# A graph-attention block: counting and projection in one event order, and the maxima of three heads moved into the projection

## The diff under test

- Turns and units stand in one list of events with a common ring of four banks. Four groups of the count stand ahead of it; units of head 0 begin after six turns; a unit carries two or three groups, every second turn one.
- In every fourth group DVE also makes the destination one-hots (as equalities rather than signs), so that its piece is added in one operation instead of two. ACT leaves those groups out.
- The loads are reordered (weights first, x in parts); the first head's low weight half is subtracted by POOL instead of DVE.
- The maxima of heads 0 and 1 are taken beside units 3 to 9 of head 2, those of head 2 beside units 2 to 9 of head 3. `edge_maxima` is left with head 3 in layer 1, and with the one head in layer 2.
- DVE reads the turned mask in PSUM; ACT no longer copies it.
- The row of scores, and in layer 2 the two rows of offsets, are stored to device memory, four bytes to a node, and loaded again spread over the partitions, where PE matmuls and ACT copies did it.

```diff
+                          self.table[0:TILE_E, g, 1, :].unsqueeze(2).to_broadcast([TILE_E, GROUP, P]), ALU.is_equal)
+        for j in range(GROUP):
+
+            ins = dve.tensor_scalar(self.key_slot(g * GROUP + j)[:, 0:KEYS], self.iota[0:TILE_E, 0:KEYS],
+                                    self.table[0:TILE_E, g, 0, j:j + 1], -0.5, ALU.add, ALU.is_equal)
+        ins.then_inc(self.dve_onehots, 1)
 
     def act_keys(self, act, g):
+        if self.by_dve(g):
+            return
...
-        dve.scalar_tensor_tensor(out=upper, in0=windows(bank[:, 1:KEYS + 1]), scalar=0.5, in1=piece, op0=ALU.mult,
-                                 op1=ALU.add).then_inc(self.differed, 1)
-        dve.wait_ge(self.differed, g + 1)
-        dve.scalar_tensor_tensor(out=piece, in0=windows(bank[:, 0:KEYS]), scalar=-0.5, in1=upper, op0=ALU.mult,
-                                 op1=ALU.add).then_inc(self.added, 1)
+        if self.by_dve(g):
+            dve.tensor_tensor(piece, windows(bank[:, 0:KEYS]), piece, ALU.add).then_inc(self.added, 1)
+        else:
+            dve.scalar_tensor_tensor(out=upper, in0=windows(bank[:, 1:KEYS + 1]), scalar=0.5, in1=piece, op0=ALU.mult,
+                                     op1=ALU.add).then_inc(self.differed, 1)
+            dve.wait_ge(self.differed, self.stepped(g) + 1)
+            dve.scalar_tensor_tensor(out=piece, in0=windows(bank[:, 0:KEYS]), scalar=-0.5, in1=upper, op0=ALU.mult,
+                                     op1=ALU.add).then_inc(self.added, 1)
...
+def store_column(nc, eng, column, dram, sem):
+
+    full = (NT - 1) * P
+    with nc.allow_non_contiguous_dma(reason="one number of a node per partition and tile"):
+        eng.dma_start(dram[0:1, 0:full].rearrange("o (t p) -> p (o t)", p=P), column[:, 0:NT - 1]).then_inc(sem, 16)
+        eng.dma_start(dram[0:1, full:N].rearrange("o (t p) -> p (o t)", p=LAST), column[0:LAST, NT - 1:NT]).then_inc(sem, 16)
...
+    LEAD_GROUPS = 4
+    SPLIT_AT = (8, 5, 5)
...
+    unit_of = lambda j, t: ("unit", j, t)
+    events = [("turn", n) for n in range(DC)]
+    for t in range(8):
+        events.append(unit_of(0, t))
+        first = DC + 2 * (t if t < 3 else t - 1)
+        if t != 3 and first < len(turns):
+            events += [("turn", n) for n in range(first, min(first + 2, len(turns)))]
+    events += [unit_of(*divmod(n, NT)) for n in range(8, heads * NT)]
+    assert len(events) == len(turns) + heads * NT == len(set(events))
+    at = {event: e for e, event in enumerate(events)}
+    groups = [[] for _ in events]
+    waiting = list(range(LEAD_GROUPS, GROUPS_E))
+    for e, event in enumerate(events):
+        take = 2 + event[2] % 2 if event[0] == "unit" else 1 - event[1] % 2
+        groups[e], waiting = waiting[0:take], waiting[take:]
+    counted_at = 1 + max(e for e in range(len(events)) if groups[e])
...
+    maxima = [[] for _ in events]
+    tiles = list(range(NT))
+    for t, take in zip(range(3, NT), (1, 1, 1, 1, 2, 2, 2)):
+        maxima[at[unit_of(2, t)]] = [("mask", 0, 2, i) for i in tiles[0:take]]
+        tiles = tiles[take:]
+    tiles = list(range(NT))
+    for t, take in zip(range(2, NT), (1, 1, 1, 1, 1, 1, 2, 2)):
+        maxima[at[unit_of(3, t)]] = [("mask", 2, 1, i) for i in tiles[0:take]]
+        tiles = tiles[take:]
...
+            for j in range(heads - 1):
+                sp.wait_ge(event_done, at[unit_of(j, NT - 1)] + 1)
+                store_column(nc, sp, attention[:, :, j], spread_dram[j:j + 1, :], row_stored[j])
+                if j < 2:
+                    sp.wait_ge(count.counted, 1)
+                else:
+                    sp.wait_ge(w_lo_ready, heads)
+                sp.wait_ge(row_stored[j], 32)
+                sp.dma_start(spread_of[j], spread_dram[j:j + 1, :].rearrange("o (a b) -> o a b", a=5)
+                             .to_broadcast([P, 5, FIVE])).then_inc(row_spread[j], 16)
...
+            pool.wait_ge(w_scaled, 1)
+            for k in range(kc):
+                ins = pool.tensor_tensor(w_lo(0)[:, k, :], w32[:, k, :], w_hi(0)[:, k, :], ALU.subtract)
+            ins.then_inc(w_lo_ready, 1)
...
+            def make_mask(m):
+
+                _, first, k, t = jobs[m]
+                if m == 0:
+                    act.wait_ge(count.counted, 1)
+                if m >= 2:
+
+                    act.wait_ge(job_product, m - 1)
+                act.activation(mask_t[:, m % 2, :, 0:rows(t)], s.CT[:, :, t * P:t * P + rows(t)], ACT.Relu,
+                               scale=NO_EDGE, bias=barrier[:, 0:1]).then_inc(mask_made, 1)
...
+            for e in range(len(events)):
+                if e + 1 < len(events):
+                    for g in groups[e + 1]:
+                        count.act_keys(act, g)
+                event(e)
+                for job in maxima[e + 1] if e + 1 < len(events) else ():
+                    make_mask(number[job])
...
+            def take_maxima(m, e):
+                _, first, k, t = jobs[m]
+                r = rows(t)
+                dve.wait_ge(event_done, e + 1)
+                dve.wait_ge(job_product, m + 1)
+                if t == 0:
+                    for j in range(first, first + k):
+                        dve.wait_ge(row_spread[j], 16)
+                for j in range(first, first + k):
+                    taken = maxima_to(m) - k + j - first
+                    if taken >= 1:
+
+                        dve.wait_ge(maximum_taken, taken)
+                    five = lambda ap: ap.rearrange("p (a b) -> p a b", a=5)
+                    ins = dve.tensor_tensor_reduce(out=five(junk[0:r, 0:N]), in0=spread_of[j][0:r, :, :],
+                                                   in1=five(job_banks(m).bitcast(BF16)[0:r, 0:N]), scale=1.0,
+                                                   scalar=NO_EDGE * 2, op0=ALU.subtract, op1=ALU.max,
+                                                   accum_out=greatest[0:r, t, j:j + 1])
+                    ins.then_inc(maximum_taken, 1)
+                dve.wait_ge(maximum_taken, maxima_to(m))
+                dve.nop().then_inc(mask_done, 1)
...
+                for c in range(NT):
+                    ins = pe.transpose(out[0:rows(t), c * P:(c + 1) * P], mask_t[:, m % 2, c, 0:rows(t)],
+                                       s.ident_bf[:, :])
+                ins.then_inc(job_product, 1)
...
+        @block.sync
+        def _(sp):
+            store_column(nc, sp, attention[:, :, first], spread_dram[first:heads, :], row_stored)
+            sp.wait_ge(row_stored, 32)
+            sp.dma_start(att_b[:, 0:N], spread_dram[first:heads, :].to_broadcast([P, N])).then_inc(row_spread, 16)
+            if offsets_b is not None:
+                sp.wait_ge(rest_ready, 2)
+                for i in range(2):
+                    store_column(nc, sp, rest[:, :, i], spread_dram[i:i + 1, :], rest_stored[i])
+                for i in range(2):
+                    sp.wait_ge(rest_stored[i], 32)
+                    sp.dma_start(offsets_b[:, i, 0:N], spread_dram[i:i + 1, :].to_broadcast([P, N])
+                                 ).then_inc(offsets_spread, 16)
+                sp.wait_ge(offsets_spread, 32)
...
-                dve.wait_ge(mask_copied, t + 1)
-                for j in range(heads):
-                    r = rows(t)
-                    dve.wait_ge(spread_copied, 3 * (j + 1))
-                    ins = dve.tensor_tensor_reduce(out=shifted[0:r, :], in0=mask[0:r, t % 2, :], in1=att_b[0:r, j, :],
-                                                   scale=1.0, scalar=NO_EDGE * 2, op0=ALU.add, op1=ALU.max,
-                                                   accum_out=greatest[0:r, t, j:j + 1])
-                    link(ins)
-                dve.nop().then_inc(tile_done, 1)
+                dve.wait_ge(mask_turned, t + 1)
+                r = rows(t)
+                dve.wait_ge(row_spread, 16)
+                if t >= 1:
+
+                    dve.wait_ge(tile_done, t)
+                dve.tensor_tensor_reduce(out=shifted[0:r, 0:N], in0=att_b[0:r, 0:N],
+                                         in1=mask_banks(s, t)[0:r, 0:N], scale=1.0, scalar=NO_EDGE * 2,
+                                         op0=ALU.subtract, op1=ALU.max, accum_out=greatest[0:r, t, first:heads]
+                                         ).then_inc(tile_done, 1)
+            dve.wait_ge(tile_done, NT)
...
-                act.activation(mask[0:r, t % 2, 0:1024], lead[0:r, :], ACT.Copy, scale=NO_EDGE)
-                act.activation(mask[0:r, t % 2, 1024:NPAD], tail[0:r, 0:NPAD - 1024], ACT.Copy, scale=NO_EDGE
-                               ).then_inc(mask_copied, 1)
...
-            if offsets_b is not None:
-                act.wait_ge(offsets_spread, 1)
-                for i in range(2):
-                    for g in range(3):
-                        act.activation(offsets_b[:, i, g * 512:g * 512 + width[g]],
-                                       s.ps[[0, 1, 2, 5, 6, 7][3 * i + g]][:, 0:width[g]], ACT.Copy)
```

(246 more changed lines are left out.)

161 lines of the change are left out of this document (68 added, 93 removed).

## The computation

```python
def _gat_layer(x, src, dst, W, a_src, a_dst, bias, concat):
    h = (x @ W).reshape(N, H, C)          # layer 1: H=4, C=512; layer 2: H=1, C=768
    al_s = jnp.einsum('nhc,hc->nh', h, a_src)
    al_d = jnp.einsum('nhc,hc->nh', h, a_dst)
    e = jax.nn.leaky_relu(al_s[src] + al_d[dst], 0.2)
    m = jax.ops.segment_max(e, dst, num_segments=N)
    ex = jnp.exp(e - m[dst])
    ...
```

## Baseline

| | |
|---|---|
| time, median of 3 runs | 2191.75 us (2189.44 to 2194.76) |
| profiled execution: time / span | 2190.95 / 2189.2 us |
| busy share of the span: PE / DVE / ACT / POOL | 80% / 60% / 51% / 30% |
| mean granted TensorE clock | 0.891 |

### Profiler output for the unedited kernel

One profiled execution on the slowest core, in us unless ns is written; L12 is line 12 of the kernel. 1 busy time (PEld: TensorE's weight loads), 2 busy tenths in 40 slices (PEclk: granted clock), 3 DMA queues, 4 the chain that ended last, 5 costly groups with the idle time before them and its releaser, 6 DMA issues. The chain is left out here.

```text
span 2189.2 us, 31569 instructions
## 1 busy us (share of the span) xinstructions
PE 1761.3 (80%) x11538; PEld 986.8 (45%) x11539; DVE 1304.8 (60%) x2268; ACT 1113.9 (51%) x2007; POOL 646.0 (30%) x725
## 2 busy tenths in 40 slices
PE   4899952999997899579649898989899974348992
PEld 2455421555554466345325444445454442325661
DVE  8577557877774311386356768676857545636324
ACT  4888143877773200364414666666666912435430
POOL 6696000533341000042201424242424502420003
PEclk9799955999999899589779999999999987569996
DMA  3011000011001611031240000000000012178436
GB/s 120 34 39 40 1 0 22 12 34 34 32 32 62 209 40 34 1 107 44 95 134 23 23 1 23 1 22 1 8 1 1 1 44 80 45 270 284 156 110 232
DMA packets 78568, 134.26 MB, mean 61 GB/s; under 512 B 10598, under 2 KB 49766, under 8 KB 78416
## 3 DMA queue, kind: packets, MB, share of 16 engines
q1 hardware_dynamic: 72432, 105.84, 14.3%
q0 software_dynamic: 5984, 26.39, 3.6%
HBM read 85.37 MB, written 46.83 MB: 60 GB/s over the span
## 5 line engine op out<-in xcount | busy, mean ns | idle before, releaser
L1947 POOL TENSOR_TENSOR a_p_lo<-a_work,a_p_hi 128x416 f16<-128x416 f32 (+3 forms) x220 | 216.7, 1009 | 437.4 <-ACT a_p_hi L2013 437.4
L1140 POOL TENSOR_TENSOR x<-g_work,g_p_hi 128x416 f16<-128x416 f32 (+1 forms) x120 | 122.3, 1039 | 336.1 <-ACT g_p_hi L1134 335.3
L2059 DVE TENSOR_REDUCE a_maxima<-bank 128x1 f32<-128x418 f32 (+3 forms) x360 | 196.0, 586 | 28.4 <-PE bank L2148 25.5
L2004 ACT ACTIVATE a_work<-bank 128x416 f32<-128x416 f32 (+2 forms) x360 | 165.8, 513 | 51.6 <-PE bank L2170 50.6
L390 POOL TENSOR_SCALAR h_hi<-e_iota,e_table 125x128 f16<-125x128 f16 x240 | 157.6, 675 | 46.0 <-PE bank L590 26.3
L2013 ACT ACTIVATE a_p_hi<-a_work 128x832 f16<-128x832 f32 (+2 forms) x180 | 161.6, 898 | 5.2
L74 PE MATMUL bank<-g_p_hi,h_hi 128*128 128x416 f16 (+1 forms) x480 | 163.6, 341 | 0.0
L76 PE MATMUL bank<-g_p_hi,h_lo 128*128 128x416 f16 (+1 forms) x480 | 163.1, 340 | 0.0
L75 PE MATMUL bank<-x,h_hi 128*128 128x416 f16 (+1 forms) x480 | 163.1, 340 | 0.0
L2148 PE MATMUL bank<-a_k,a_q 128*128 128x418 f16 (+3 forms) x360 | 110.8, 354 | 54.8 <-DVE a_k L2047 27.4
L409 ACT ACTIVATE h_lo<-e_iota,e_table 125x241 f16<-125x241 f16 x320 | 126.9, 488 | 18.9 <-DVE e_table L468 18.9
(11 more groups left out here) (355 smaller groups left out, 4743.3 us busy)
## 6 DMA issues: line engine op xcount, KB each, us to landing
x_w<-in_L_ffn_W SPq DMA_DIRECT2D x48, 384.0 KB, 4.1
slot_rows<-a_stack SPq DMA_DIRECT2D x2, 5184.0 KB, 23.7
x_row<-slot_rows SPq DMA_DIRECT2D x27, 384.0 KB, 3.9
slot_out<-x_y SPq DMA_DIRECT2D x27, 384.0 KB, 2.4
x<-in_x SPq DMA_DIRECT2D x2, 3456.0 KB
qkv_w<-in_L_ffn_Wqkv SPq DMA_DIRECT2D x18, 384.0 KB, 3.4
p_w<-in_L_gnn_W SPq DMA_DIRECT2D x4, 1536.0 KB, 6.8
w<-in_L_gnn_W SPq DMA_DIRECT2D x16, 384.0 KB, 5.7
```

The source lines that it names most:

```text
L1947: ins = pool.tensor_tensor(p_lo[0:r, n % RING, hd, 0:w], work[0:r, n % RING, hd, 0:w], p_hi[0:r, n % RING, hd, 0:w], ALU.subtract)
L2004: ins = act.activation(work[0:r, n % RING, hd, 0:w], s.ps[2 * (n % 2) + hd][0:r, 0:w], ACT.Exp, scale=scale)
L2059: ins = dve.tensor_reduce(maxima[0:rows(t), hd * NT + t, g:g + 1], bank[0:rows(t), 0:w], AX.X, ALU.max)
```

## Measured

Change in run time: +0.27%.

| | before | changed |
|---|---|---|
| median | 2191.99 us (2187.46 to 2195.70, 10 runs) | 2198.10 us (2192.26 to 2201.02, 10 runs) |
| ratio to before | | 1.0027, 95% interval 1.0016 to 1.0039 |
| span of the profiled execution | 2189.2 us | 2195.0 us |

What follows compares the result with a forecast made beforehand. POOL was to bound the count, then DVE, with PE, the units left. Layer 1 gains 37 us (units end 17 later, stage behind 54 shorter), layer 2 gains 4: 41 less, 2150 us, likely between 2126 and 2182.

Steps and rivals of the forecast that it cites:

- The step that failed in layer 2: Layer 2's matmul tail becomes two stores and loads of some 10 us, an estimate: 4 us less.
- DVE's 30 maxima: Beside the units left after the count: 30 maxima of 1.49 us, about 47 us with their accumulator reads.
- The end of the count: Front: POOL's work is the same, starting some 6 us later, so the count ends near 188 us, some 20 units to go.
- 75 us for PE: PE's time on the some 20 units left after the count; DVE was to need more.
- From the end of the count to the end of the units: The some 20 units left, with DVE's passes, maxima and splits, were to take some 95 to 100 us.
- The stage behind: Stage after the units in layer 1: shrinks from 86 us to ten maxima and overheads, about 32 us, 54 less.
- The way named for a slower end: Last 20 units: PE's clock falls to 0.50, 153 us instead of 98, kernel 2205 us; chance of slower 0.10.
- the units were to end near 290 us: Front: end of the units, 17 us later than in the kernel before.
- in place of 37: Layer 1's gain: stage behind the units 54 us shorter, units ending 17 us later.
- the 41 forecast: Whole kernel: 41 us less, from layer 1's 37 and layer 2's 4, giving 2150 us.

## Review

### Why the prediction was wrong

**The main cause: rows sent through device memory, four bytes to a node.** The changed kernel stores each row of scores or offsets to device memory and loads it again, spread over 128 partitions. With layer 2's rows spread by PE matmuls and ACT copies again and nothing else altered, the kernel took 2181.89 us, 0.9973 of the kernel before. With the rows of heads 0 and 1 stored earlier and nothing else altered it took 2184.49 us (0.9984). With both, and layer 1's last row by PE, it took 2167.29 us (0.9900), some 27 us under what the changed kernel is estimated to take on the same chip. The changed kernel had lost 6 us, so either of the two trips by itself decides the sign; so would the cost of the front, below.

**The step that failed in layer 2** is the price of its trips. The forecast replaced the tail of the stage (from the last maximum to the first use of the offsets) by two stores and loads of some 10 us, an estimate without a row for such a store, and so found the stage 4 us shorter; for the row of scores at the start of the stage it put nothing. The tail took 25.1 us, 2.5 times the estimate (15.5 with PE matmuls and ACT copies), and the first maximum came 15.4 us after the start of the stage (10.9 before). The stage went from 46.5 to 58.8 us. Most of a trip is the store: 11.3 us from its issue to the issue of the load, which landed 4.1 us later. That the number of 4-byte pieces makes it slow is likely, since stores of 384 KB landed in 2.3 us, but no run changed the pieces alone.

**The same trips in the front (counting and projection) were left out of the sum.** The forecast counted DVE's 30 maxima, but put nothing for the arrival of their rows. The stores of heads 0 and 1 stood in one queue behind loads that wait for the end of head 1, and one behind the other; DVE waited 15.3 us, and PE, which needs the banks that DVE frees (23.1 us of such waits, the longest 12.1), ran 36 matmuls from 220 to 240 us at a granted clock of 0.66, where before it ran 94 at full clock. Storing them earlier cut the wait to 5.2 us and the time by about 10.

**The end of the count was taken for the end of POOL's one-hots.** The forecast had POOL set the pace and the count end near 188 us with some 20 units to go. POOL kept nearly to its time (last one-hot at 190.2), but the count closed at 205.4 us, with 18 units to go. What came after POOL is the rest of the count on other engines: DVE, which makes the last group's one-hots itself, began the last of them at 196.0 us, PE the last of the count's matmuls at 196.8, DVE the last addition to CT at 200.0, and the self loops took it from 203.6 on, between the operations of units. The trace of the kernel before had shown such a gap, 19 us from POOL's last one-hot to the close of the count (205.7 and 224.7). By the forecast's own figures, 188 and 75 us for PE, the units without the maxima beside them would have ended at 263 us, ten sooner than before. With the new front alone (event order, fourth groups on DVE, loads) and all maxima behind the units, they ended 8.7 us later than before, and the kernel took 2199.03 us, 10.4 over the kernel before. To break even, the count would have had to close 23.3 us sooner for the six more units that it left; in that kernel it closed 14.7 sooner.

**What was right.** DVE sets the pace beside the maxima of heads 0 and 1: it is busy 43.96 of 48 us from 230 to 278 us, at 1.46 us a maximum (1.49 forecast). Beside those of head 2 PE was the busier one (39.41 of 44 us, DVE 33.34). From the end of the count to the end of the units 95 to 100 us were forecast; it was 117, of which 15.3 are the wait. The stage behind was to take 32 us and took 31 (322.9 to 354.3). The way named for a slower end, PE at a granted clock of 0.50 through the last 20 units, did not come: 0.74 beside head 2's units and 0.97 beside head 3's.

Put together: the units were to end near 290 us, and the stage behind them began at 322.9, some 33 later: 17 because the count closed later and 15 for the rows' wait. So layer 1 gained 4 us in place of 37. Layer 2 lost 12 in place of gaining 4. That is 49 us, and the forecast missed by 48. With the trips mostly off the path the change is worth 21 us, half of the 41 forecast; what is still missing is in the main the late end of the count.

### What to carry to other kernels

When a transfer replaces matmuls and copies on the path, price the whole round trip (store, wait, load) from a row of the same shape, and not by its bytes: here 5,000 of them took longer to store than 384 KB. Work moved under another stage needs its inputs there in time: follow the queue that brings them, in its order. The last operation of the engine that sets the pace is not the end of its stage: look in the trace for what still follows it, here 15 to 19 us. And a stage that ends sooner gains nothing where it leaves more work to the engine that bounds the next one.

### What the runs showed of the hardware

- A store of 1250 single float32 numbers, one per partition and tile, took 9.4 to 12.3 us from its issue to the issue of the load that waits for it; a load that spreads a row over 128 partitions (625 KB) landed 4.0 to 9.5 us after its issue. With three such stores fewer, the profile's page counts 3,888 packets under 512 B less (19,702 and 15,814), about one for each number stored.
- DVE's maximum took 1.46 us with the bfloat16 mask read from PSUM, 1.49 us with it in SBUF over 1280 instead of 1250 columns. That is 1.166 ns a column both times: reading PSUM cost nothing here, and ACT's copy of the mask was saved.
